# Two batches' scores inside the context projections, the first maxima stored there, and the absolute sums spread out

## What was changed

The late slot moves from slot 2 to slot 3. The scores of batches 0 and 1 are computed inside context steps 8 to 15, two units a step (before: those of batch 0 in steps 12 to 15). The maxima of batch 0 are turned at step 12 and stored before the late slot's rows are copied; the output weights are loaded after the maxima of batch 1 are stored. The eight later absolute sums fall on steps 1 to 14 (before: on steps 1 to 8), and the weight totals and scales come after the context steps. The feed-forward norm weights lie over the quantiser's input buffers and are loaded when quantising is done.

```diff
-ABS_STEP = 1
-SCORES_STEP = 12
-SCORES_EACH = PAIRS // (B - SCORES_STEP)
-QK_STEPS = {6: 0, 9: 1, 11: 3}
+ABS_AT = {1: 4, 3: 5, 5: 6, 7: 7, 9: 8, 11: 9, 13: 10, 14: 11}
+SCORES_AT = {8 + i: (i // 4, 2 * (i % 4)) for i in range(8)}
+QK_STEPS = {4: 0, 6: 1, 9: 2}
-LATE_SLOT = 2
+LATE_SLOT = 3
...
-    (lnw,), e = over(r_c, ("lnw", [P, F], F32))
+    (lnw,), e = over(r_i, ("lnw", [P, F], F32))
...
-            sp.wait_ge(kl_ready, B)
-            for to, start in ((qs_late[96:101], qs[0][96:101]), (ks_late[96:103], ks[0][96:103])):
-                sp.dma_start(to.bitcast(F32), start.bitcast(F32)).then_inc(qk_in[LATE_SLOT], 16)
-            sp.wait_ge(qk_in[LATE_SLOT], 32)
-            load_qk(LATE_SLOT)
-            sp.dma_start(wo_f[:, :, :], wo).then_inc(wo_in, 16)
...
             def attention_step(b):
                 store_max(b - 1)
-                if 2 <= b < B - 2:
+                if b == 1:
+                    sp.wait_ge(kl_ready, B)
+                    for to, start in ((qs_late[96:101], qs[0][96:101]), (ks_late[96:103], ks[0][96:103])):
+                        sp.dma_start(to.bitcast(F32), start.bitcast(F32)).then_inc(qk_in[LATE_SLOT], 16)
+                    sp.wait_ge(qk_in[LATE_SLOT], 32)
+                    load_qk(LATE_SLOT)
+                elif b < B - 2:
                     sp.wait_ge(st_done, (b - 1) * UNITS)
                     load_qk(b + 2)
+                if b == 2:
+                    sp.dma_start(wo_f[:, :, :], wo).then_inc(wo_in, 16)
...
-            sp.wait_ge(st_done, (B - 1) * UNITS)
+            sp.wait_ge(quant_done, QN)
             sp.dma_start(lnw[:, :], ...).then_inc(lnw_in, 16)
...
             def ctx_step(b):                                  # ScalarE
-                n = b - ABS_STEP + ABS_EARLY
-                if ABS_EARLY < n + 1 < WCH:
-                    load_abs(n + 1)
+                if b in ABS_AT and ABS_AT[b] + 1 < WCH:
+                    load_abs(ABS_AT[b] + 1)
...
-                if ABS_EARLY <= n < WCH:
-                    sum_abs(n)
+                if b in ABS_AT:
+                    sum_abs(ABS_AT[b])
...
+            for b in range(B):
+                ctx_step(b)
+                if b == 12:
+                    turned_max(0)
             for b in range(1, STEPS):
                 attention_step(b)
-                if b == 3:
+                if b == 4:
                     act.wait_ge(wo_in, 16)
                     copy_high(wo_h[:, :, :], wo_f[:, :, :]).then_inc(wo_high, 1)
...
             for b in range(B):                                # VectorE
                 ctx_step(b)
                 if b == 1:
                     constant_rows()
-                if b == SCORES_STEP - 2:
-                    weight_sums()
-                if b == SCORES_STEP - 1:
-                    weight_scales()
-                if b >= SCORES_STEP:
-                    for u in range(SCORES_EACH):
-                        largest_scores(0, (b - SCORES_STEP) * SCORES_EACH + u)
-            split_max(0)
-            for b in range(1, B):
+                if b in SCORES_AT:
+                    old, first = SCORES_AT[b]
+                    for u in range(first, first + 2):
+                        largest_scores(old, u)
+                if b == 11:
+                    split_max(0)
+            split_max(1)
+            weight_sums()
+            weight_scales()
+            for b in range(2, B):
...
             for b in range(B):                                # TensorE
                 ctx_step(b)
-                if b == SCORES_STEP - 1:
-                    weight_totals()
-                if b >= SCORES_STEP:
-                    for u in range(SCORES_EACH):
-                        scores(0, (b - SCORES_STEP) * SCORES_EACH + u)
-            for b in range(1, B):
+                if b == 12:
+                    turn_maxima(0)
+                if b in SCORES_AT:
+                    new, first = SCORES_AT[b]
+                    for u in range(first, first + 2):
+                        scores(new, u)
+            for u in range(PAIRS):
+                if u > 0:
+                    behind(1, u)
+            weight_totals()
+            for b in range(2, B):
                 for u in range(PAIRS):
                     scores(b, u)
                     behind(b, u)
```

More of the change, by code:

```diff
@@ L184, in flamingo_block @@
     (oh, ol), e = over(r_wo, ("oh", [P, HPG, P], F32R), ("ol", [P, HPG, P], F32R))
-    (lnw,), e = over(r_c, ("lnw", [P, F], F32))
-    assert e <= r_wo
+    (lnw,), e = over(r_i, ("lnw", [P, F], F32))
+    assert e <= r_a
     (xb0, xb1, x1_0, x1_1, xd, xq_f, xq, act0, act1, ident_b), e = over(
@@ L633, in _ @@
             act.wait_ge(q_done, B // XG * HPG)
-            for b in range(B):
-                ctx_step(b)
             def exps(b, *units):
@@ L699, in attention_step @@
                     inverse_sums(b - 3)
-                if b <= B:
+                if 2 <= b <= B:
                     turned_max(b - 1)
@@ L837, in constant_rows @@
             def constant_rows():
-                for i in (0, 1, 3):
+                for i in (0, 1, 2):
                     nc.vector.tensor_copy(qs[i][96:101, :, :], aq_f[96:101, :, :]).then_inc(alibi_set, 1)
@@ L882, in weight_scales @@
                 dve.wait_ge(w_total, 1)
-                nc.vector.tensor_scalar(w_mean, wide[1][:, 1, 0:3], 1.0 / (D * F), Q_EPS, ALU.mult, ALU.max).then_inc(wstat, 1)
+                nc.vector.tensor_scalar(w_mean, wide[1][:, 1, 400:403], 1.0 / (D * F), Q_EPS, ALU.mult, ALU.max).then_inc(wstat, 1)
                 dve.wait_ge(wstat, 2)
@@ L933, in normalise @@
                                                    op0=ALU.mult, op1=ALU.mult).then_inc(o_ready, 1)
-            split_max(0)
-            for b in range(1, B):
+            ctx_low(0)
+            for b in range(B):
+                ctx_step(b)
+                if b == 1:
+                    constant_rows()
+                if b in SCORES_AT:
[8 more added lines that the diff above has]
+            for b in range(2, B):
                 for u in range(PAIRS):
@@ L942, in _ @@
                 split_max(b)
-                if b == 4:
+                if b == 5:
                     dve.wait_ge(wo_high, 1)
@@ L1145, in weight_totals @@
                 pe.wait_ge(wstat, 1)
-                pe.wait_ge(ql_ready, B // XG * HPG)
-                nc.tensor.matmul(wide[1][:, 1, 0:3], ones_all[:, :], w_sum, start=True, stop=True).then_inc(w_total, 1)
+                pe.wait_ge(s_maxed, 2 * PAIRS)
+                nc.tensor.matmul(wide[1][:, 1, 400:403], ones_all[:, :], w_sum, start=True, stop=True).then_inc(w_total, 1)
             def scores(b, u):
@@ L1152, in scores @@
                     pe.wait_ge(qk_in[b % SLOTS], qk_count(b))
-                if b == 0 and u == 1:
+                if b == 2 and u == 1:
                     pe.wait_ge(w_scale_set, 1)
```

## What the kernel has to compute

```python
def attention(query, key, value, mask, Wq, Wk, Wv, Wo):   # 16 query heads, 4 key heads of 32
    Q = (query @ Wq).reshape(b, q_len, G, Hpg, dh) / math.sqrt(dh)
    K = (key @ Wk).reshape(b, kv_len, G, dh)
    V = (value @ Wv).reshape(b, kv_len, G, dh)
    scores = jnp.einsum('bqghd,bkgd->bghqk', Q, K) + m * rel     # ALiBi, then the mask
    w = jax.nn.softmax(scores, axis=-1)
    return jnp.einsum('bghqk,bkgd->bqghd', w, V).reshape(...) @ Wo

def weight_quant(w):
    s = 1.0 / jnp.clip(jnp.mean(jnp.abs(w)), EPS, None)
    return jnp.clip(jnp.round(w * s), -1.0, 1.0) / s

def ffn(x, w_gate, w_up, w_down, ln_weight):                 # bit_linear quantises x and w
    h = silu(bit_linear(x, w_gate)) * bit_linear(x, w_up)
    return bit_linear(rms_norm(h, ln_weight), w_down)

x = x + jnp.tanh(g_xattn[0]) * attention(layernorm(x), ctx, ctx, mask, ...)
x = x + jnp.tanh(g_ffn[0]) * ffn(layernorm(x), ...)
```

## The kernel as it stood

| | before |
|---|---|
| time, median of 3 runs | 578.21 us (577.47 to 579.21) |
| the profiled execution: its time, its span | 578.13 us, 576.3 us |
| PE, DVE, ACT, POOL busy | 501.7, 366.6, 346.5, 219.9 us |
| last keys of the context steps end on PE | 155.4 us |
| a steady batch (between the same reductions, at 284.09 and 295.76) | 11.67 us |

### Profiler output for the unedited kernel

The page is one execution under the profiler, slowest core; times in us unless marked ns, Lnnn a source line. Parts: engine busy times, 40 slices in busy tenths (PEclk is TensorE's granted clock), DMA queues, the critical chain, the costliest instruction groups (busy, mean ns, idle before and its releaser), DMA issues.

```text
span 576.3 us, 8789 instructions
## 1 busy us (share of the span) xinstructions
PE 501.7 (87%) x3086; PEld 318.7 (55%) x3106; DVE 366.6 (64%) x671; ACT 346.5 (60%) x578; POOL 219.9 (38%) x238
## 2 busy tenths in 40 slices
PE   2699599979829989999999998589999999999984
PEld 1699599969815444444454444235555555555442
DVE  3785355336635778887788875266667666666751
ACT  1335658654204676666676676447777777777762
POOL 1010000000616532656364730155555556666540
PEclk9999989989956999999999999889999999999997
DMA  7778979999474675769777802000011111111000
GB/s 185 248 228 290 362 256 339 288 293 249 150 171 143 147 175 124 157 156 211 146 158 152 197 4 92 1 0 15 24 38 36 36 36 36 36 38 38 28 19 27
DMA packets 29259, 76.81 MB, mean 133 GB/s; under 512 B 4350, under 2 KB 15822, under 8 KB 27302
## 3 DMA queue, kind: packets, MB, share of 16 engines
q1 hardware_dynamic: 24038, 51.16, 33.7%
q0 software_dynamic: 3456, 12.58, 7.8%
q10 hardware_dynamic: 1728, 12.58, 6.5%
HBM read 57.29 MB, written 9.85 MB: 116 GB/s over the span
## 4 chain that ended last, share of the span: by engine, by line
PE 61%; DVE 11%; ACT 10%; issue 7%; DMA 6%; POOL 3%; SPq 1%; ACTq 0%; POOLq 0%; DVEq 0%
PE bank L1092 11%; PE wide L1255 9%; PE wide L1092 7%; PE bank L1185 6%; PE bank L1175 6%; PE wide L1161 6%; PE bank L1133 6%; PE bank L1188 5%; PE bank L1275 3%; DVE row_max L894 3%; DMA ct<-ctx_t 3%; ACT p_t L644 3%; ACT yq L760 2%; DMA wq_f<-wq 2%; DMA qs<-nm_t 1%
## 5 line engine op out<-in xcount | busy, mean ns | idle before, releaser
L894 DVE TENSOR_REDUCE row_max<-wide 100x2 f32<-100x722 f32 x128 | 110.3, 902 | 43.8 <-PE wide L1161 43.4
L644 ACT ACTIVATE p_t<-bank 121x400 f32<-121x400 f32 x192 | 92.6, 504 | 61.9 <-PE bank L1175 58.2
L1255 PE MATMUL wide<-w_q,xq 128*128 128x512 bf16 (+1 forms) x400 | 95.8, 384 | 1.8 <-ACT xq L691 0.8
L516 POOL TENSOR_TENSOR z<-h,lnw 128x512 f32<-128x512 f32 (+1 forms) x52 | 66.7, 1283 | 30.4 <-DVE h L1005 30.0
L1255 PEld LDWEIGHTS wide<-w_q,xq 128*128 128x128 bf16 (+1 forms) x416 | 39.5, 100 | 48.9 <-issue 6.4
L735 ACT ACTIVATE act<-wide,small 128x512 f32<-128x512 f32 (+1 forms) x52 | 35.7, 688 | 50.6 <-PE wide L1255 39.9
L1175 PE MATMUL bank<-qs,ks 103*121 103x400 f32 x144 | 51.4, 390 | 12.4 <-DMA qs<-nm_t 9.6
L1161 PE MATMUL wide<-ks,qs 101*100 101x362 f32 x192 | 51.8, 357 | 9.4 <-DVE row_max L894 8.3
L487 POOL TENSOR_SCALAR w_q<-quant_in 128x1024 bf16<-128x1024 f32 x24 | 29.3, 1223 | 74.9 <-DMA ks<-m_scratch 45.5
L1275 PE MATMUL bank<-w_q,yq 128*128 128x512 bf16 (+1 forms) x204 | 50.5, 392 | 2.3 <-ACT yq L760 1.0
L475 POOL DMA_DIRECT2D quant_in<-w_ffn x24 | 14.3, 596 | 98.9 <-DVE small L885 92.4
(11 more groups left out here) (137 smaller groups left out, 945.7 us busy)
## 6 DMA issues: line engine op xcount, KB each, us to landing
quant_in<-w_ffn POOLq DMA_DIRECT2D x24, 512.0 KB, 6.4
ct<-ctx_t SPq DMA_DIRECT2D x16, 722.0 KB, 8.4
abs_b<-w_ffn ACTq DMA_DIRECT2D x8, 1024.0 KB, 7.6
ks<-k_all SPq DMA_DIRECT2D x36, 181.0 KB
q_scratch<-qhl SPq DMA_DIRECT2D x16, 400.0 KB, 4.8
qs<-q_scratch SPq DMA_DIRECT2D x12, 400.0 KB
abs_a<-w_ffn ACTq DMA_DIRECT2D x4, 1024.0 KB, 7.6
xb<-x SPq DMA_DIRECT2D x12, 256.0 KB, 2.6
```

The lines of the kernel that those rows point to most:

```text
L516: nc.gpsimd.tensor_tensor(z[par][0:rows, c], h[0:rows, c], lnw[0:rows, c], ALU.mult).then_inc(z_done, 1)
L644: nc.scalar.activation(p_t[:, j, :], bank[j % 2][0:KT, 0:HQ], ACT.Exp).then_inc(exp_done, 1)
L894: nc.vector.tensor_reduce(row_max[b % 2][:, 2 * u:2 * u + 2], wide[u % 2][0:SQ, :, 0:SK], AX_X, ALU.max).then_inc(s_maxed, 1)
L1255: mm = nc.tensor.matmul(wide[j % 2][0:rows, m, :], xq[:, c, 0:rows], w_q[:, m * C + c, 512 * j:512 * j + 512], start=(c == 0), stop=(c == ...
```

## Measured

The edit saved 1.0% of the run time.

The changed kernel takes 572.59 us (median of seven runs, 567.73 to 576.09) against 579.21 us: ratio 0.9898, 95% interval 0.9864 to 0.9933. Run again beside other kernels it took 574.26 us against 578.18 us, ratio 0.9890 (0.9810 to 0.9971). It is faster by about 1%, some 6 us, where 12.5 us were forecast. The range held the time.

The account below looks back on a forecast made before the run. TensorE was taken to bound both stages but stand still between them. Gain 17 + 2 - 4 + 2 - 4.5 = 12.5 us, hence 565.7 us, 559 to 573 in 8 of 10 cases.

Parts of the forecast that it names:

- TensorE's stand between the two: Between context stage and attention: TensorE no longer idles there, so batch 2 starts about 17 us sooner.
- the clock: TensorE's granted clock, 0.73 from 140 to 180 us before the change, should stay up, worth 2 us more.
- the added scores: Context stage: eight further pairs of scores cost 2.6 us, 4 us allowed with their interleaving.
- relieved loads: Context stage: absolute sums' loads spread out and quantiser's weight loads moved behind relieve its DMA, credited 2 us.
- returned wait: In batch 2: batch 1's maxima queue behind the late slot and TensorE waits, costing 4 to 5 us.
- The route to no gain: Batch 0's slot late for step 8, returned bubble lowers clock: 5 and 8 us, ending at 579; slower 0.06.

## Looking back

### Why the prediction was half right

Two parts of the kernel matter here: the context stage, from the first key product to the copy of the late slot's rows, and the tail, from there to the end. The sum of the forecast had 17 us for TensorE's stand between the two, 2 us for the clock, a cost of 4 us for the added scores, 2 us for relieved loads and a cost of 4.5 us for a returned wait. The first term held; the other four together were too kind by some 6 us. The steps that failed are the size of the returned wait and the cost of the context stage.

**The main cause of the gain was named rightly.** The forecast was that TensorE's stand between the context stage and attention would go. Batch 2's scores start 2.40 us after the last keys are in, against 20.06 us, which is the 17 us forecast. The tail fell from 419.8 us to 408.8 us (410.9 us in a second trace), and the kernel became about 1%, or 6 us, faster. Moving batch 1's scores into the stage had no part in it that can be measured: with these left behind the stage the kernel took 573.4 us, against 574.3 us for the changed kernel on that chip. What both have is that batch 0's maxima are stored before the last keys are in, so that its transposed products run at once.

**The returned wait was mis-sized.** The forecast set 4 to 5 us for the wait for batch 1's maxima behind the late slot, by a landing time measured while little else was loading. It was 8.06 and 6.04 us in two traces. The same change that moved the store of the maxima moved the quantiser's loads to that very moment (160.64 us), and the DMA engines were full from 168 to 180 us (shares of 1.04 to 1.10). With those loads held until the maxima had landed, the wait was 1.91 us and the kernel took 568.7 us, against 574.3 us for the changed kernel on that chip (the intervals of the two overlap). The order on the queue has its part as well: with the store issued ahead of the late slot, batch 1's wait went, but batch 2's maxima then waited 5.5 us behind the next loads, and the kernel took 577.0 us, no faster than the changed one. With batch 1's scores behind the stage it was the same: no wait for batch 1's maxima, 5.0 us for batch 2's. The Trainium skill's page "DMA: Bandwidth & Descriptors" states under "Queues, rings and completion order" that each DMA engine takes descriptors in the order of a queue's ring and goes round between the queues it has work for; the traces agree with both halves, by the run with the store ahead (no wait left for batch 1's maxima) and the run with the other queue's loads held (1.91 us).

**The clock was credited too early.** The forecast gave 2 us for a clock that stays up. It stood at 0.91 from 140 to 180 us against 0.73, but fell to 0.50 again in the returned wait and was 0.68 in the 4 us after. What it was worth was not measured by itself. For the tail, 17 + 2 - 4.5 = 14.5 us were forecast and 11.0 and 8.9 measured, 3.5 to 5.6 us less.

**The context stage cost more than forecast.** The forecast allowed 4 us for the added scores and credited 2 us for relief by spreading and moving loads, a net loss of 2 us. The stage took 86.0 us before, and 88.8, 94.1, 91.9 and 87.8 us in four executions with the changed one: 1.8 to 8.1 us more, 4.6 us on average, against a single trace of before. The relief came in bytes and not in time: the stage moved 20.9 to 21.4 MB in these four, against 22.9 MB before. With six of the loads for the sums cut to a sixteenth (15.4 MB), the same stage with the same added scores took 83.7 us, and the kernel 566.1 us. So the added scores do not by themselves hold the stage at 88 us or more; what they cost alone was not measured.

What made it longer than before is seen in part. Batch 1's second score unit waits until ScalarE has copied out batch 0's maxima, and ScalarE first splits a context block that comes late: 1.6, 2.6, 3.7 and 2.2 us in the four executions, a wait inside the stage that the kernel before does not have and the forecast did not name. Context loads run through the chain of waits in two stretches (17.1 and 12.4 us, before one of 16.6). But with batch 1's scores behind the stage this wait is gone and the stage took 87.7 us in one trace, so the rest stays open. That the operand loads, issued two or three steps earlier on the queue of the context loads, push those back is argued and was not tried alone. Putting the sums back on eight successive steps gave a stage of 96.5 us in one trace and 576.0 us for the kernel, not separable from the changed kernel.

**The sum.** An average of 4.6 us lost in the stage, and 8.9 to 11.0 us won behind it, leave 4.3 to 6.4 us, and the runs show about 6. The route to no gain was that batch 0's operands come late for its scores and that the returned wait lowers the clock. The first did not come: TensorE waits for no operands inside the stage in the four traces; the stage lost its time in other ways. The second came, with a clock of 0.50, for a shorter stretch than before.

### What to carry to other kernels

Before work is moved into a stage to fill a wait elsewhere, look at that stage's DMA share, and at what each moved unit waits for there: here 1.5 MB less to load gave no time back, and a moved unit brought a wait for an engine that itself stood behind a late load. A wait for a small transfer is not removed by taking away what it waited behind once; list what stands ahead of it on its queue, and what other queues load at that moment, for the next few batches too. And compare two traces of one kernel where a stage is bound by its loads: a single one can mislead by as much as the change is worth.

### What the runs showed of the hardware

Two executions of the same kernel differed by 9.5 us of span, 5.3 us of it in the stage in which the DMA share was 1.03 for 40 us (100 to 140 us, in both). A store of two parts of 6.2 KB took 5.6 us from issue to use behind about 1.1 MB on its queue, and 9.9 us when two loads of 512 KB on another queue had started 4.4 us ahead of it. A value projection of 24 products took 2.62 us at a granted clock of 1.00, and 4.41, 4.55 and 5.03 us at 0.61, 0.62 and 0.51, each of these behind a TensorE wait of 2.6 to 3.7 us.
